# Two FFN stages: main columns of the first batch ahead of the outliers

**Profiler page.** The page is one execution under the profiler, slowest core; times in us unless marked ns, Lnnn a source line. Parts: engine busy times, 40 slices in busy tenths (PEclk is TensorE's granted clock), DMA queues, the critical chain, the costliest instruction groups (busy, mean ns, idle before and its releaser), DMA issues.

```text
span 1259.8 us, 19422 instructions
## 1 busy us (share of the span) xinstructions
PE 1157.4 (92%) x6724; PEld 987.5 (78%) x6724; DVE 942.0 (75%) x1829; ACT 666.1 (53%) x1194; POOL 316.3 (25%) x284
## 2 busy tenths in 40 slices
PE   6599999877789998699879999999999999999988
PEld 6488888666568887477677888888888888888866
DVE  4567675778677886998367787877777777777885
ACT  5477776255411111544346666666666666666641
POOL 2566665476300000000212121111212121111122
PEclk9799999999889999799899999999999999999999
DMA  6000000443100000200212122322222222222212
GB/s 217 1 1 0 0 0 1 122 133 104 39 34 1 0 0 1 90 1 0 88 34 60 55 82 53 79 56 76 60 72 64 68 64 70 63 72 56 53 42 76
DMA packets 42928, 65.76 MB, mean 52 GB/s; under 512 B 14032, under 2 KB 16976, under 8 KB 42848
## 3 DMA queue, kind: packets, MB, share of 16 engines
q1 hardware_dynamic: 40256, 56.27, 15.0%
q0 software_dynamic: 2592, 8.46, 2.4%
HBM read 58.48 MB, written 6.09 MB: 51 GB/s over the span
## 4 chain that ended last, share of the span: by engine, by line
PE 47%; DVE 2%; DMA 1%; ACT 1%; issue 0%; SPq 0%; DVEq 0%
PE ps L31 14%; PE ps L32 14%; PE ps L33 14%; PE ps L1871 1%; PE ps L1872 1%; PE ps L1851 1%; DMA raw_in<-in_Wqkv 0%; DVE xh L2175 0%; DMA over_sums<-den_row 0%; DVE XTl L2180 0%; PE ps L1925 0%; DVE X L2239 0%; DVE K L2130 0%; DVE QT1l L2118 0%; DVE T L2102 0%
## 5 line engine op out<-in xcount | busy, mean ns | idle before, releaser
L2062 ACT ACTIVATE E<-ps 128x512 f32<-128x512 f32 x64 | 38.2, 597 | 132.1 <-PE ps L33 131.9
L561 POOL TENSOR_TENSOR PTl<-PT,PTh 128x512 fp32r<-128x512 f32 x64 | 82.2, 1286 | 57.2 <-ACT PTh L489 57.2
L1998 ACT ACTIVATE SW<-ps 64x512 f32<-64x512 f32 x128 | 76.1, 594 | 8.7 <-DVE T L2102 5.6
L31 PE MATMUL ps<-XTh,Wi0h 128*128 128x256 f32 x256 | 73.4, 287 | 0.0
L33 PE MATMUL ps<-XTh,Wi0l 128*128 128x256 f32 x256 | 73.1, 285 | 0.0
L32 PE MATMUL ps<-XTl,Wi0h 128*128 128x256 f32 x256 | 73.0, 285 | 0.0
L2251 DVE TENSOR_TENSOR E<-E,bias 128x512 f32<-128x512 f32 x64 | 44.3, 692 | 37.7 <-ACT E L2062 37.7
L33 PE MATMUL ps<-XTh,Wi1l 128*128 128x256 f32 x256 | 72.4, 283 | 0.0
L32 PE MATMUL ps<-XTl,Wi1h 128*128 128x256 f32 x256 | 72.4, 283 | 0.0
L31 PE MATMUL ps<-XTh,Wi1h 128*128 128x256 f32 x256 | 72.3, 282 | 0.0
L2102 DVE TENSOR_TENSOR T<-ps,rope_q 128x512 f32<-128x512 f32 x64 | 44.2, 690 | 34.4 <-PE ps L33 34.2
(11 more groups left out here) (355 smaller groups left out, 4101.4 us busy)
## 6 DMA issues: line engine op xcount, KB each, us to landing
over_sums<-den_row SPq DMA_DIRECT2D x64, 256.0 KB, 3.7
stage<-in_Wqkv SPq DMA_DIRECT2D x30, 384.0 KB, 4.3
stage<-in_Wo SPq DMA_DIRECT2D x28, 256.0 KB, 4.1
ctx_in<-in_ctx SPq DMA_DIRECT2D x8, 256.0 KB, 5.2
X<-in_x SPq DMA_DIRECT2D x1, 2048.0 KB, 10.7
w_down_quantized<-H SPq DMA_DIRECT2D x8, 256.0 KB, 2.0
wdT<-w_down_quantized SPq DMA_DIRECT2D x2, 1024.0 KB, 6.5
out_x<-X SPq DMA_DIRECT2D x8, 256.0 KB, 2.0
```

Of the source, the lines that this page charges most:

```text
L31: pe.matmul(out, ah, bh, start=start, stop=False)
L561: pool.tensor_tensor(by_group(PTs[1], g), by_head(PT[:, g % 2]), by_group(PTs[0], g).bitcast(F32), ALU.subtract).then_inc(pt_lo, 1)
L1998: act.activation(SW[to * HF:(to + 1) * HF], psQ(half)[(1 - to) * HF:(2 - to) * HF], ACT.Copy)\
```

**Old kernel.**

- time, median of 3: 1261.78 us (1261.5 to 1263.89)
- profiled execution: time, span: 1261.62 us, 1259.8 us
- PE busy (matmuls): 1157.4 us, 92%
- PEld busy (weight loads): 987.5 us, 78%
- DVE busy (VectorE): 942.0 us, 75%
- ACT busy (ScalarE): 666.1 us, 53%
- POOL busy (GpSimd): 316.3 us, 25%
- mean granted TensorE clock: 0.97

**Task.**

```python
BLK, FP8_MAX, GSCALE_DIV, SELECT = 16, 448.0, 448.0 * 6.0, 128

def _quant_act(x2d, reorder_index, select_num):
    g = jnp.maximum(jnp.max(jnp.abs(x2d)) / GSCALE_DIV, 1e-08)
    xr = (x2d / g)[:, reorder_index]
    n = xr.shape[1] - select_num
    normal = _fp8_block_qdq(xr[:, :n])
    outl = xr[:, n:]
    q1 = _fp8_block_qdq(outl)
    q2 = _fp8_block_qdq(outl - q1)
    return jnp.concatenate([normal, q1, q2], axis=1), g

A, g = _quant_act(x2, ri_in, SELECT)          # 1024 x 512
gate = A @ Wg.T * g                           # 1376 columns
up = A @ Wu.T * g
h = jax.nn.silu(gate) * up
Am, gm = _quant_act(h, ri_mid, SELECT)        # 1024 x 1376
y = Am @ Wd.T * gm
...
x = x + _L0_ffn_ref(_layernorm(x), ...)
```

**Modification.** In the up stage, for the first batch only, the 384 main columns are turned as soon as they are written (the tenth link of VectorE's chain), their low part is made by a subtracting matmul and a second ScalarE copy, and the gate product runs its chunks 0 to 2 in all three column pieces; the outliers are turned after the first piece, and chunk 3 follows at the end. The transposes of `keep_clock` ahead are 24 instead of 42 and, behind the turn, none instead of 14. In the down stage VectorE finishes the main columns of batch 0 (`leave(0, 0)`) and begins those of batch 1 (`enter(1, 1)`) before it rounds the outliers of batches 0 to 3; the copy of the outliers of batch 0 comes after them.

```diff
--- before.py
+++ after.py
@@ -1177,7 +1177,7 @@
     link(dve.tensor_scalar(inv, inv, g[:, 1:2], None, ALU.mult))
 
 
-def ffn0_up(nc, sem, ps, ident, W, H, hb, rhb, xb, g):
+def ffn0_up(nc, sem, ps, ident, minus, W, H, hb, rhb, xb, g):
 
     with ExitStack() as here:
         sb = sb_in_stack(nc, here)
@@ -1185,9 +1185,11 @@
         sc, inv, bm = sb("u_sc", [P, D // BLK]), sb("u_inv", [P, D // BLK]), sb("u_bm", [P, 3, SELECT // BLK])
         ATh, ATl = sb("u_ATh", [P, 2, KC, P], F32R), sb("u_ATl", [P, 2, KC, P], F32R)
         T = sb("u_T", [P, I0])
-        names = "max_part max_turned max_whole scale_link a_ready at_psum at_hi at_lo gate_psum up_psum tanh_ready u_ready h_ready hb_ready rhb_ready"
+        names = "max_part max_turned max_whole scale_link a_ready at_psum at_hi at_lo main_psum main_hi main_rest main_lo gate_psum up_psum tanh_ready u_ready h_ready hb_ready rhb_ready"
         S = {n: sem("u_" + n) for n in names.split()}
         psA = lambda u: ps[:, u, :]
+        quantized = sem("u_link")
+        MAIN, MAIN_WRITTEN = D - SELECT, 10
         gate = ps[:, 2:5, :].rearrange("p c n -> p (c n)")
         up = ps[:, 5:8, :].rearrange("p c n -> p (c n)")
         with nc.Block() as block:
@@ -1201,6 +1203,42 @@
                         last = pe.transpose(psA(u)[:, k * P:(k + 1) * P], A[:, u, k * P:(k + 1) * P], ident[:])
                     last.then_inc(S["at_psum"], 1)
 
+                def turn_main():
+
+                    pe.wait_ge(quantized, MAIN_WRITTEN)
+                    for k in range(KC - 1):
+                        last = pe.matmul(psA(0)[:, k * P:(k + 1) * P], A[:, 0, k * P:(k + 1) * P], ident[:], start=k == 0,
+                                         stop=k == KC - 2, is_transpose=True)
+                    last.then_inc(S["main_psum"], 1)
+
+                def subtract_main():
+                    pe.wait_ge(S["main_hi"], 1)
+                    pe.matmul(psA(0)[:, 0:MAIN], minus[:], ATh[:, 0, 0:KC - 1], start=False, stop=True,
+                              skip_group_check=True).then_inc(S["main_rest"], 1)
+
+                def turn_outliers():
+
+                    pe.wait_ge(S["a_ready"], 1)
+                    pe.transpose(psA(1)[:, MAIN:D], A[:, 0, MAIN:D], ident[:]).then_inc(S["at_psum"], 1)
+
+                def first_gate():
+
+                    pe.wait_ge(S["main_hi"], 1)
+                    pe.wait_ge(S["main_lo"], 1)
+                    for i, (c, n) in enumerate(IC):
+                        for k in range(KC - 1):
+                            mm3(pe, gate[:, c:c + n], ATh[:, 0, k], ATl[:, 0, k], W[0][0][:, k, c:c + n],
+                                W[0][1][:, k, c:c + n], k == 0, False)
+                        if i == 0:
+                            turn_outliers()
+                    pe.wait_ge(S["at_hi"], 1)
+                    pe.wait_ge(S["at_lo"], 2)
+                    for c, n in IC:
+                        k = KC - 1
+                        last = mm3(pe, gate[:, c:c + n], ATh[:, 0, k], ATl[:, 0, k], W[0][0][:, k, c:c + n],
+                                   W[0][1][:, k, c:c + n], False, True)
+                    return last
+
                 def product(out, u, w, pieces):
                     for c, n in pieces:
                         for k in range(KC):
@@ -1209,11 +1247,14 @@
                     return last
 
                 def body(pe, b, u, more):
-                    pe.wait_ge(S["at_hi"], b + 1)
-                    pe.wait_ge(S["at_lo"], b + 2)
-
-                    need(pe, S["u_ready"], b)
-                    product(gate, u, W[0], IC).then_inc(S["gate_psum"], 1)
+                    if isinstance(b, int) and b == 0:
+                        first_gate().then_inc(S["gate_psum"], 1)
+                    else:
+                        pe.wait_ge(S["at_hi"], b + 1)
+                        pe.wait_ge(S["at_lo"], b + 2)
+
+                        need(pe, S["u_ready"], b)
+                        product(gate, u, W[0], IC).then_inc(S["gate_psum"], 1)
                     need(pe, S["h_ready"], b)
                     product(up, u, W[1], IC[:-1])
                     if more:
@@ -1221,9 +1262,9 @@
                     product(up, u, W[1], IC[-1:]).then_inc(S["up_psum"], 1)
 
                 pe.sem_inc(S["at_lo"], 1)
-                keep_clock(pe, up, ident, 42)
-                turn(0, 0)
-                keep_clock(pe, up, ident, 14)
+                keep_clock(pe, up, ident, 24)
+                turn_main()
+                subtract_main()
                 rows_loop(body)(pe)
                 whole_maximum(pe, S, g, psA(0)[:, 0:P], ident)
 
@@ -1243,12 +1284,17 @@
                         hi(b + 1, 1 - u)
 
                 act.sem_inc(S["up_psum"], 1)
-                hi(0, 0)
+                act.wait_ge(S["main_psum"], 1)
+                act.activation(ATh[:, 0, 0:KC - 1], psA(0)[:, 0:MAIN], ACT.Copy).then_inc(S["main_hi"], 1)
+                act.wait_ge(S["main_rest"], 1)
+                act.activation(ATl[:, 0, 0:KC - 1], psA(0)[:, 0:MAIN], ACT.Copy).then_inc(S["main_lo"], 1)
+                act.wait_ge(S["at_psum"], 1)
+                act.activation(ATh[:, 0, KC - 1], psA(1)[:, MAIN:D], ACT.Copy).then_inc(S["at_hi"], 1)
                 rows_loop(body)(act)
 
             @block.vector
             def _(dve):
-                link = Chain(dve, sem("u_link"))
+                link = Chain(dve, quantized)
 
                 def quantize(b, u):
                     link.row(b)
@@ -1280,7 +1326,9 @@
                     dve.reciprocal(rhb[:, b], hb[:, b]).then_inc(S["rhb_ready"], 1)
 
                 quantize(0, 0)
-                lo(0, 0)
+                dve.wait_ge(S["at_hi"], 1)
+                dve.tensor_tensor(ATl[:, 0, KC - 1], psA(1)[:, MAIN:D], ATh[:, 0, KC - 1].bitcast(F32), ALU.subtract)\
+                   .then_inc(S["at_lo"], 1)
                 rows_loop(body)(dve)
                 dve.wait_ge(S["hb_ready"], B)
 
@@ -1469,7 +1517,7 @@
                         dve.wait_ge(S["a_ready"], b - 1)
                     if isinstance(b, int) and b == 1:
 
-                        dve.wait_ge(S["a_ready"], 1)
+                        dve.wait_ge(S["normal_ready"], 1)
                     dve.tensor_tensor(blocks(V[:, u]), blocks(H[:, b, 0:N]), bcast(inv[:, b, 0:N // BLK], BLK), ALU.mult)\
                        .then_inc(S["v_scaled"], 1)
                     dve.wait_ge(S["v_scaled"], b + 1)
@@ -1502,7 +1550,12 @@
                         dve.tensor_tensor(blocks(a[:, 0:N]), blocks(v), bcast(nsc[:, b, 0:N // BLK], BLK), ALU.mult)\
                            .then_inc(S["normal_ready"], 1)
                         dve.wait_ge(S["normal_ready"], b + 1)
-                    dve.tensor_copy(a[:, N:I0], RO[:, b]).then_inc(S["a_ready"], 1)
+                    if not (isinstance(b, int) and b == 0):
+                        take_outliers(b, u)
+
+                def take_outliers(b, u):
+
+                    dve.tensor_copy(A[:, u, N:I0], RO[:, b]).then_inc(S["a_ready"], 1)
 
                 outlier = Chain(dve, sem("d_outlier"))
                 by_block = lambda x: x.rearrange("p b (k e) -> p b k e", e=BLK)
@@ -1557,11 +1610,12 @@
                 enter(0, 0)
                 link(dve.tensor_scalar(nsc[:], hb[:], g[:, 1:2], 1.0 / FP8_MAX, ALU.mult, ALU.mult))
                 link(dve.tensor_scalar(nsc[:], nsc[:], LEAST, -1.0, ALU.max, ALU.mult))
+                leave(0, 0)
+                enter(1, 1)
                 outliers_rounded(0)
                 outliers_left(0)
                 outliers_left_rounded(0)
-                leave(0, 0)
-                enter(1, 1)
+                take_outliers(0, 0)
                 for b in range(B):
                     body(dve, b, b % 2, B - 1 - b)
                 add(B - 1, (B - 1) % 2)
@@ -1588,7 +1642,7 @@
                 work = H[:].rearrange("p b i -> p (b i)")
                 ffn0_prepare_weights(nc, t, sem, ps, ident, X, stats, mv, rstd, minus_half, w_down, work, pick, W, minus, packed, xb)
                 ffn0_gather_x(nc, t, sem, ps, ident, X, mv, rstd, pick, H, xb, g, packed, w_ffn1, w_ffn1_stored)
-            ffn0_up(nc, sem, ps, ident, W, H, hb, rhb, xb, g)
+            ffn0_up(nc, sem, ps, ident, minus, W, H, hb, rhb, xb, g)
         ffn0_down(nc, sem, ps, ident, w_down, X, stats, mv, H, hb, rhb, g, minus)
```

**Forecast.** TensorE was taken to set the end in both stages, through what holds back its first product. Up stage 3.8 us plus down stage 1.2 us gave 5.0 us less, so 1256.8 us, range 1254.8 to 1258.9.

**Outcome.** The edit hardly moved the run time (-0.23%).

The changed kernel took 1260.2 us, median of 20 runs (1255.06 to 1262.95). The kernel before, run beside it, took 1262.75 us (1261.06 to 1264.14). The medians differ by 2.55 us. The ratio of the two kernels' runs is 0.9977, with a 95% interval of 0.9969 to 0.9986: 2.9 us less, with 1.8 to 3.9 us inside the interval. The forecast was 5.0 us less, and a time no higher than 1258.9 us.

The account below looks back on a forecast made before the run.

Parts of the forecast that it names:

- the clock and the added instructions: Up stage start: half clock, costing 1.0 us before, would cost probably 1.5 us; added subtract and instructions about 0.1 us.
- all of it carried to the end: Both stages: the summed early starts, 3.8 us up and 1.2 us down, 5.0 us, reach the kernel's end undiminished.
- a way to no gain: Both stages: TensorE at 1.2 GHz several microseconds more, VectorE late delaying TensorE; some 5 us lost, 1262.0 us; within 0.2%: 0.06.

**Why the prediction was wrong.**

The three stretches of the eight traces, in us. The first runs from the start to the scale step (TensorE's turn of the largest value, from which the up stage's scale is formed), the second to the up stage's last tanh (ScalarE's first step on a batch's finished gate product), the third to the down stage's last addition, the fourth to the end of the span:

| kernel | ahead | up stage | down stage | rest |
|---|---|---|---|---|
| before | 360.32 | 130.52 | 121.62 | 647.3 |
| before, again | 360.00 | 130.51 | 121.61 | 647.1 |
| changed | 363.44 | 126.27 | 122.06 | 647.4 |
| changed, again | 362.72 | 126.22 | 122.07 | 647.1 |
| only the up stage changed | 362.16 | 126.19 | 121.61 | 647.5 |
| only the down stage changed | 364.17 | 129.14 | 121.73 | 648.1 |
| changed, TensorE's wait filled | 359.36 | 125.68 | 120.40 | 647.3 |
| changed, VectorE 1.2 us later | 362.78 | 126.23 | 121.70 | 647.2 |

**The outcome and its main cause.** The kernel became 2.9 us faster (ratio 0.9977, 0.9969 to 0.9986), where 5.0 us were forecast. The gain comes from the up stage, 130.5 us before and 126.2 after, where the first batch's gate product starts 3.46 us earlier and then runs at 2.4 GHz from its first matmul on. With this part alone the up stage took the same 126.19 us and the kernel had a ratio of 0.9981 (0.9969 to 0.9992). The down stage's part, forecast at 1.2 us, gave nothing: alone it had a ratio of 0.9996 (0.9986 to 1.0006) and took 121.73 us in the stage against 121.6. It won 1.1 us at the start of the stage, and a fall of TensorE's clock in mid-stage took them back.

**The up stage: right in direction, and near in size because two errors offset each other.** The prediction had the first product 4.4 us earlier and then took 0.6 us off for the clock and the added instructions: 3.8 us. The product came 3.46 us earlier, since the chain behind the main columns (turn, copy, subtracting matmul, copy) took 2.89 us, from 370.27 to 373.16, where 1.9 us were put down. For 0.48 us of that the turn stood behind the 24 spare transposes, which took 5.35 us, all at half clock. The clock went the other way than forecast. Before, the first product ran at 0.50 until about 375.5, and from product to tanh it took 8.73 us. After, the clock was at 1.00 when the product started, and it took 7.92. 3.46 + 0.81 = 4.27 us, half a microsecond more than forecast. That the sum came near is luck. VectorE starts batch 1 0.26 us later than before, and this cost nothing later on.

Not all of this gain can be put down to the new order. With only the down stage changed, the old up stage, of which nothing was altered, met the clock at 1.00 at its first product and took 129.14 us. Against that the new order is worth 2.9 us; the other 1.4 us hang on where the clock changes. It was up at the first product in all five traces with the new up stage, and in one of the three with the old. How often the old stage meets it up, the runs do not show.

**The down stage: the step that failed is "all of it carried to the end".** The start was sized well. VectorE's rounding of batch 1 began 1.07 us earlier, and the first product 1.22 us earlier where 0.9 us were forecast. TensorE gained even more, because its half-clock stretch from 525.7 to 532.5 at the first batch was gone: the turn of batch 1 came 2.8 us earlier in the stage (532.52 - 489.71 against 536.45 - 490.84). But VectorE, busy without a pause, sets the pace of the batches behind it, so only its 1.1 us went on. In the middle of the stage TensorE waits 2.38 us for a low part that ScalarE copies late, behind the step for another batch. Before, the clock stayed at 1.00 behind that wait. With everything 1.1 us earlier the clock fell to 0.50 (569.2 to 572.6), just where TensorE takes over as the engine that sets the pace. That cost 1.55 us, more than the 1.1 gained. The clock fell there in all three traces that had the new order of the down stage and nothing added to it (both of the changed kernel, and the one with only the down stage changed, where it cost 1.20 us), and in none of the three with the old order.

That this is the cause, and not the pace of VectorE or ScalarE, was shown by two kernels. With 18 spare transposes in that wait the clock stayed up and the stage took 120.40 us instead of 122.06. That is 1.22 us less than before, the size of the forecast, made of VectorE's 1.1 us and a remainder of 0.1. With the wait left alone and VectorE made 1.2 us later, so that the wait came about where it stood with the old order, the clock stayed up too, and the stage took 121.70 us: more work, and 0.36 us less time.

What sorts the seven traces with this wait is its place in the stage. It ended 78.94 to 78.96 us behind the last tanh in the three with the fall, and 80.03 to 80.15 us behind it in the four without. The time from the start of the span does not sort them: the wait ended at 567.90, 568.65 and 572.27 with the fall, and at 568.40, 569.16, 570.54 and 570.89 without. Why the clock falls at the one place and not at the other stays open.

The Trainium skill says of the clock gate (TensorE: Matmul & The Clock Gate, section on the HAM clock gate) that the activity window is free-running and "doesn't reset when your kernel starts". The traces agree as far as they go: at the start of the kernel, where nothing was changed, a matmul of the same form took 0.36 us in the first trace before and 0.56 us at the same time in the second trace of the changed kernel, although TensorE had begun this run of matmuls 0.2 us earlier there (at 9.60 and not at 9.82).

```profile
13.84 0.36 PE L31 MATMUL ps<-Wkvh,CTh 128*128 128x256 f32 x1
```

```profile
13.79 0.56 PE L31 MATMUL ps<-Wkvh,CTh 128*128 128x256 f32 x1
```

**What the stages together explain.** -4.25 us in the up stage and +0.44 in the down stage make -3.81 us between the two first traces, a ratio of 0.9970. This lies at the edge of the measured interval. Where the remaining 0.9 us went is open: they may lie ahead of the change, or in runs of the kernel before whose up stage met the clock up, or be chance. The part ahead, whose instructions are the same, took 359.4 to 364.2 us in the six traces with new code and 360.0 and 360.3 in the two of before. In the first pair the difference of 3.1 us has two kinds of places: the first weights of the kernel landed later (ScalarE's first copy began at 7.12 us and not at 6.28), and TensorE ran at half clock where it had not before, as in this stretch, before and after (the clock is the third number from the end, 1.00 for 2.4 GHz):

```profile
234.00:242.00 8.00, 6.70 (x35) 5.15 (x35) 6.98 (x22) 3.00 (x5) 5.21 (x6) 1.00 0.65 178
```

```profile
234.00:242.00 8.00, 6.05 (x26) 4.62 (x25) 5.46 (x20) 1.20 (x2) 5.65 (x6) 0.75 0.69 207
```

The same stretch was at 1.00 in the three traces whose part ahead took 359.4 to 360.3 us, and at 0.71 to 0.79 in the five with 362.2 to 364.2. With the wait filled the part ahead took only 359.36 us, so the new code can have it as short as the old. Whether it is later on average, by up to a microsecond or so, stays open: with the up stage's part alone the stage gained 4.3 us and the interval of the whole time ends at 3.9 us.

**The size of the miss.** The median was 1260.2 us, 3.4 us above the forecast and 1.3 above the end of its range. The range was laid around a median of three runs, 1261.78 us. Over 20 runs the same kernel took 1262.75 us, so 1.0 us of the miss was the starting point. The down stage lacked 1.6 us (0.44 us longer, where 1.2 less was forecast), and the up stage gained 0.45 us more than forecast. The other 1.2 us are not explained by the two stages as the traces show them. The direction was right. That the change is worth more than 0.2% holds for the ratio itself, at 0.23%, but the interval reaches down to 0.14%. The prediction also named a way to no gain, in which gaps ahead of the first products hold the clock down in both stages. The clock did take back the gain of one stage, but behind a wait in its middle, which the prediction did not name, and not at its start.

**What to carry to other kernels.**

A gain at the start of a stage is not yet carried. Follow it to the later waits of the engine whose clock is gated, here one of 2.38 us on TensorE, and count a half-clock stretch behind such a wait as a possible cost, here 1.2 to 1.55 us against a gain of 1.1. Where the wait can't be removed, try spare transposes into a free PSUM region; 2.1 us of them bought 1.66 us here. To judge a change of a few microseconds in a kernel of 1260, compare the stages from mark to mark over several traces: in two traces of one kernel they repeated to 0.1 us, while the part ahead, which nobody had touched, lay anywhere within 4.8 us. But a stage that nobody had touched can move too: the old up stage took 130.5 us in two traces and 129.1 in a third.

**What the runs showed of the hardware.**

- The same wait of 2.38 us on TensorE was followed by a fall from 2.4 to 1.2 GHz or by none, depending on where it came: moving it by about 1.1 us was enough, in either direction.
- Adding two VectorE passes of 0.68 and 0.43 us shortened the stage from 122.06 to 121.70 us.
- At the first batch of the down stage the clock was at 0.50 from 525.7 to 532.5 before, and at 1.00 after, with the main columns ahead. It need not stay up there: in the kernel with the mid-stage wait filled, which has the new order too, TensorE waited 2.36 us for the outliers instead of 2.17, and the clock was at 0.50 from 521.7 to 525.1 behind it. What decides it was not tested. In the changed kernel TensorE was 2.8 us ahead behind this stretch, of which VectorE let 1.1 us through.
- Two traces of one kernel repeat the up and the down stage to 0.1 us and can differ in the clock elsewhere: the part of the program ahead of them, the same in all eight traces, took 359.4 to 364.2 us.
